# The opening of a fused wavelet, attention and FFN kernel: compact band tables, another order of transfers, one normalisation on VectorE

### What does this kernel compute?

```python
# x (32, 256, 256); two low-pass wavelet levels along the tokens: 256 -> 131 -> 69
h = two_level_filter(x, h0)                        # stride 2, 8 taps, zero padding
h = h + attention(layernorm(h))                    # 16 heads of 16, causal, W (768, 256), bias
def ffn(y):                                        # 256 -> 1024 -> 256
    z = bit_linear(y, w1)                          # act: 127/max|row|, rounded; weights: sign-like by mean|w|
    z = silu(depthwise_conv1d(z, conv_w) + conv_b) # 3 taps along the tokens
    return bit_linear(z, w2)
out = h + ffn(layernorm(h))                        # (32, 69, 256)
```

### What does the change do?

The band tables hold a row of taps once (N + 2 columns) where they held it twice, and the tile has 128 partitions: rows 66 to 127 are zeros that VectorE writes, 64 rows come through SyncE's queue and the last two through ScalarE's. The constants (`early`) move to SyncE's queue behind x0 and x1, followed by the q/k weights, then x2 and x3. The products of a constant read a constant of the program and no longer wait for VectorE. VectorE normalises batch 1 in one operation behind the statistics of batch 2; ScalarE makes the `rows` copies instead of VectorE. TensorE takes the product of x2 before it turns batch 0, and that of x3 behind turning batch 1.

```diff
-BANDS = 704
+BANDS = N + 2 + 2 * T
+UNPADDED = 64
-        fb = sb("fb", [HALF1, BANDS])
-        f1 = fb[:, 0:2 * N].rearrange("p (b n) -> p b n", n=N)
-        f2 = fb[:, 2 * N:2 * N + 2 * T].rearrange("p (b t) -> p b t", t=T)
+        fb = sb("fb", [P, BANDS])
+        f1 = fb[:, 0:N + 2]
+        f2 = fb[:, N + 2:BANDS].rearrange("p (b t) -> p b t", t=T)
...
         def _(sp):
-            sp.dma_start(fb[:], bands).then_inc(c_taps, 16)
-            for j in range(B):
+            sp.dma_start(fb[0:UNPADDED], bands[0:UNPADDED]).then_inc(c_taps, 16)
+            for j in range(2):
                 sp.dma_start(xin[:, j], x[j].rearrange("(p c) d -> p c d", c=2)).then_inc(x_in[j], 16)
+            sp.dma_start(small[:], early).then_inc(c_early, 16)
             sp.dma_start(wqk[:], wqkT.rearrange("(c p) n -> p c n", p=P)).then_inc(c_wqk, 16)
+            for j in range(2, B):
+                sp.dma_start(xin[:, j], x[j].rearrange("(p c) d -> p c d", c=2)).then_inc(x_in[j], 16)
...
-                    pe.matmul(bank[at], idle[:].broadcast_to((P, P)), idle[:].broadcast_to((P, 512)), start=True, stop=True, skip_group_check=True)
+                    pe.matmul(bank[at], nc.const_aps.tensor(1.0, (P, P), BF16), nc.const_aps.tensor(1.0, (P, 512), BF16), start=True,
+                              stop=True, skip_group_check=True)
...
             def turn_xn(j):
-                pe.wait_ge(xn_done, j + 1)
+                if j == 1:
+                    pe.wait_ge(xn_dve, 1)
+                else:
+                    pe.wait_ge(xn_done, (1, 0, 2, 3)[j])
...
-            pe.wait_ge(c_fill, 1)
             keep_clock(WARM, 6)
-            pe.wait_ge(c_taps, 16)
+            pe.wait_ge(c_taps, 32)
             for c in range(2):
                 for b in range(2):
-                    mm = pe.matmul(bank[7][:, c * 2 * T:(c + 1) * 2 * T], f1[:, b, c:N:2], f2[:, b].unsqueeze(1).broadcast_to((HALF1, 2, T)),
+                    mm = pe.matmul(bank[7][:, c * 2 * T:(c + 1) * 2 * T], f1[:, 2 * b + c:2 * b + c + N - 1:2], f2[:, b].unsqueeze(1).broadcast_to((P, 2, T)),
                                    start=b == 0, stop=b == 1)
             mm.then_inc(TT_pe, 1)
             keep_clock(1, 6)
             pe.wait_ge(TT_done, 1)
-            for j in range(B):
-                tokens(j)
+            tokens(0)
+            tokens(1)
+            keep_clock(1, 6)
+            tokens(2)
             pe.wait_ge(c_early, 16)
-            keep_clock(2, 6)
             turn_xn(0)
             keep_clock(1, 6)
             turn_xn(1)
-            keep_clock(1, 6)
+            tokens(3)
             pe.wait_ge(c_wqk, 16)
...
-            act.dma_start(small[:], early).then_inc(c_early, 16)
-            act.wait_ge(c_fill, 2)
+            act.wait_ge(c_pad, 1)
+            act.dma_start(fb[UNPADDED:HALF1], bands[UNPADDED:HALF1]).then_inc(c_taps, 16)
+            act.wait_ge(c_fill, 1)
...
             act.wait_ge(c_early, 16)
+            act.copy(rows[:, 0:9 * T].rearrange("p (n t) -> p n t", t=T), idf[0:T, 0:T].unsqueeze(1).broadcast_to((T, 9, T))).then_inc(c_cast, 1)
+            act.copy(rows[:, 9 * T:10 * T], idf[0:T, 0:T]).then_inc(c_cast, 1)
             first_norm(0)
-            first_norm(1)
             keep_xT(0)
             keep_xT(1)
             first_norm(2)
...
-            dve.memset(idle[:], 1.0).then_inc(c_fill, 1)
+            dve.memset(fb[UNPADDED:P], 0.0).then_inc(c_pad, 1)
             dve.memset(ones[:], 1.0).then_inc(c_fill, 1)
-            dve.wait_ge(c_early, 16)
-            dve.tensor_copy(rows[:, 0:9 * T].rearrange("p (n t) -> p n t", t=T),
-                            idf[0:T, 0:T].unsqueeze(1).broadcast_to((T, 9, T))).then_inc(c_cast, 1)
-            dve.tensor_copy(rows[:, 9 * T:10 * T], idf[0:T, 0:T]).then_inc(c_cast, 1)
             first_stats(0)
             first_stats(1)
             first_shift(0)
             first_stats(2)
-            first_shift(1)
+            dve.wait_ge(y_rstd, 2)
+            dve.tensor_scalar(xn[:, 1], bank[1][0:T, 0:C], y_mv[:, 1, 0:1], y_rs[:, 1:2], ALU.subtract, ALU.mult).then_inc(xn_dve, 1)
             first_stats(3)
             first_shift(2)
             first_shift(3)
```

More of the change, by code:

```diff
@@ L78, in build @@
         ones = sb("ones", [P, P])
-        idle = sb("idle", [P, 1], BF16)
         half = sb("half", [T, B])
@@ L147, in build @@
         out_saved = sem("out_saved")
-        c_fill, c_half, c_cast, c_v = sem("c_fill"), sem("c_half"), sem("c_cast"), sem("c_v")
+        c_pad, c_fill, c_half, c_cast, c_causal, c_v = sem("c_pad"), sem("c_fill"), sem("c_half"), sem("c_cast"), sem("c_causal"), sem("c_v")
         TT_pe, TT_done = sem("TT_pe"), sem("TT_done")
@@ L154, in build @@
         y_pe, y_shift, y_stat, y_mean = sem("y_pe"), sem("y_shift"), sem("y_stat"), sem("y_mean")
-        y_var, y_rstd, xn_done, y_bias = sem("y_var"), sem("y_rstd"), sem("xn_done"), sem("y_bias")
+        y_var, y_rstd, xn_done, xn_dve, y_bias = sem("y_var"), sem("y_rstd"), sem("xn_done"), sem("xn_dve"), sem("y_bias")
         xT_pe, xT_done, qk_pe, q_kept, k_kept = sem("xT_pe"), sem("xT_done"), sem("qk_pe"), sem("q_kept"), sem("k_kept")
@@ L408, in _ @@
             turn_xn(3)
-            pe.wait_ge(c_cast, 3)
+            pe.wait_ge(c_cast, 2)
+            pe.wait_ge(c_causal, 1)
             scores(0)
@@ L475, in first_norm @@
             def first_norm(j):
-                act.wait_ge(y_shift, j + 1)
+                act.wait_ge(y_shift, j + 1 if j == 0 else j)
                 act.activation(xn[:, j], bank[j][0:T, 0:C], ACT.Identity, bias=y_sh[:, j:j + 1], scale=y_rs[:, j:j + 1]).then_inc(xn_done, 1)
@@ L840, in _ @@
             dve.wait_ge(c_late, 16)
-            dve.tensor_copy(causal[:], big[0:T, CAUSAL:CAUSAL + T]).then_inc(c_cast, 1)
-            add_bias(2, 3)
+            dve.tensor_copy(causal[:], big[0:T, CAUSAL:CAUSAL + T]).then_inc(c_causal, 1)
+            add_bias(2, 2)
             fill(0)
-            add_bias(3, 4)
+            add_bias(3, 3)
             fill(1)
-            add_bias(0, 4)
-            add_bias(1, 4)
+            add_bias(0, 3)
+            add_bias(1, 3)
             absolute()
@@ L1006 @@
     bands = np.zeros((HALF1, BANDS), np.float32)
-    bands[:, :2 * N] = taps[0, TAP1 + TAPS - 2 - 2 * L1 + 4 * at + 2 * rows + np.arange(N)].reshape(HALF1, 2 * N)
-    bands[:, 2 * N:2 * N + 2 * T] = taps[1 + rows, TAP2 - (HALF1 - 1) + at + np.arange(T)].reshape(HALF1, 2 * T)
+    bands[:, :N + 2] = taps[0, TAP1 + TAPS - 2 - 2 * L1 + 4 * at[:, 0] + np.arange(N + 2)]
+    bands[:, N + 2:] = taps[1 + rows, TAP2 - (HALF1 - 1) + at + np.arange(T)].reshape(HALF1, 2 * T)
     bqk = b[:2 * C].reshape(2, NT, P).transpose(2, 1, 0).reshape(P, 4)
```

### Where does the old version spend its time?

How to read it: one execution, slowest core, us unless ns; L and a number is a source line. 1 busy time by engine, 2 the same in 40 slices (tenths; PEclk the granted TensorE clock), 3 DMA queues, 4 the chain that set the end, 5 groups by cost and what they waited for, 6 DMA issues and landing times.

```text
span 74.5 us, 1500 instructions; the slowest of 8 cores (72.7 to 74.5 us)
## 1 busy us (share of the span) xinstructions
PE 65.7 (88%) x546; PEld 49.4 (66%) x546; DVE 52.0 (70%) x150; ACT 36.9 (49%) x83; POOL 25.2 (34%) x40
## 2 busy tenths in 40 slices
PE   4999999899999999999999999959889989578620
PEld 2385564899968889889678667827677665165500
DVE  1040267599900557799997599999987999999740
ACT  3401007960629972453099637997869873204000
POOL 7800036295498000302032035143222125902500
PEclk9999999999999999999999999999999999999999
DMA  1899999982000000000000000000000000000033
GB/s 14 270 134 273 295 303 315 353 315 83 0 0 0 0 0 9 0 0 4 0 0 9 0 4 0 0 0 0 0 9 0 0 0 0 0 0 0 1 75 76
DMA packets 3137, 4.74 MB, mean 64 GB/s; under 512 B 229, under 2 KB 2041, under 8 KB 3131
## 3 DMA queue, kind: packets, MB, share of 16 engines
q1 hardware_dynamic: 2892, 4.49, 21.1%
q10 hardware_dynamic: 239, 0.16, 0.9%
HBM read 4.37 MB, written 0.28 MB: 62 GB/s over the span
## 4 chain that ended last, share of the span: by engine, by line
PE 59%; DVE 29%; issue 4%; ACT 3%; POOL 1%; DVEq 1%
PE pair L275 14%; PE pair L223 7%; PE pair L229 7%; PE pair L247 5%; PE pair L290 5%; PE pair L255 5%; DVE sl L774 4%; PE pair L345 3%; DVE hq L817 3%; PE pair L303 3%; PE pair L273 3%; DVE sl L778 2%; PE pair L390 2%; DVE sl L788 2%; DVE u L810 2%
## 5 line engine op out<-in xcount | busy, mean ns | idle before, releaser
L223 PE MATMUL pair<-idle 128*128 128x512 bf16 x48 | 16.6, 428 | 0.9 <-DVE idle L825 0.9
L345 PE MATMUL pair<-xdT,w 128*128 128x138 f32 x64 | 10.8, 291 | 1.8 <-DVE sl L778 0.9
L275 PE MATMUL pair<-k,qblk 128*128 128x69 f32 x80 | 12.3, 288 | 0.0
L345 PEld LDWEIGHTS pair<-xdT,w 128*128 128x128 f32 x64 | 9.3, 190 | 4.0 <-DVE sl L778 2.3
L275 PEld LDWEIGHTS pair<-k,qblk 128*128 128x128 f32 x80 | 11.6, 192 | 0.0
L950 POOL TENSOR_TENSOR qblk<-q,small 128x552 f32<-128x552 f32 x6 | 7.5, 1274 | 3.2 <-ACT q L490 3.2
L697 DVE TENSOR_REDUCE mx<-pair 128x5 f32<-128x345 f32 x8 | 4.1, 510 | 5.8 <-PE pair L275 5.8
L529 ACT ACTIVATE sl<-pair,small,taps_w 128x138 f32<-128x138 f32 x16 | 7.2, 461 | 1.6 <-PE pair L345 1.6
L273 PE MATMUL pair<-causal,rows 69*128 69x69 bf16 x40 | 7.9, 198 | 0.0
L223 PEld LDWEIGHTS pair<-idle 128*128 128x128 bf16 x48 | 4.9, 107 | 4.3 <-issue 1.6
L958 POOL TENSOR_TENSOR h<-att,yb 69x256 f32<-69x256 f32 x4 | 2.9, 722 | 13.3 <-DVE att L714 13.2
(11 more groups left out here) (92 smaller groups left out, 124.3 us busy)
## 6 DMA issues: line engine op xcount, KB each, us to landing
xin<-in_x SPq DMA_DIRECT2D x4, 256.0 KB, 6.4
w<-in_w1T SPq DMA_DIRECT2D x1, 1024.0 KB, 11.1
w<-in_w2T SPq DMA_DIRECT2D x1, 1024.0 KB, 12.8
wqk<-in_wqkT SPq DMA_DIRECT2D x1, 512.0 KB, 7.9
wv<-in_wvT SPq DMA_DIRECT2D x1, 256.0 KB, 8.4
fb<-in_bands SPq DMA_DIRECT2D x1, 181.5 KB
big<-in_late SPq DMA_DIRECT2D x1, 162.5 KB, 7.8
out<-res SPq DMA_DIRECT2D x1, 128.0 KB
```

The lines of the kernel that those rows point to most:

```text
L223: pe.matmul(bank[at], idle[:].broadcast_to((P, P)), idle[:].broadcast_to((P, 512)), start=True, stop=True, skip_group_check=True)
L275: mm = pe.matmul(bk[:, c * T:(c + 1) * T], qblk[:, m, j, c * P:(c + 1) * P], k[:, m, tok(j)], start=False, stop=c == QC - 1, skip_group_ch ...
L345: mm = pe.matmul(bank[FFN_BANKS[n % len(FFN_BANKS)]][:, 0:width(g)], w1[:, c, m * P:(m + 1) * P], xdT[:, c, toks(g)], start=c == 0, stop=c ...
```

### What were the times without the change?

| | |
|---|---|
| time, median of 3 runs | 76.75 us (76.74 to 76.76) |
| profiled execution | 76.43 us, span of its slowest core (core 1) 74.5 us |
| spans of the cores | 72.9, 74.5, 73.0, 73.3, 73.2, 72.7, 72.8, 73.2 us |
| busy on core 1 | TensorE 65.7 us (88%), VectorE 52.0 (70%), ScalarE 36.9 (49%), GpSimd 25.2 (34%) |
| chain that ended last | TensorE 59%, VectorE 29%, issue 4%, ScalarE 3% |

### What was expected?

It took the beginning to be bound by TensorE's own order: q's first copy 1.4 us later, less about 0.4 that vanish and 0.3 for timed against profiled runs, +0.7, so 77.45 us, range 76.2 to 78.2.

### Faster or slower?

Run time went up by 4.8%.

The changed kernel takes 80.44 us (median of 4 runs, 80.31 to 81.64) where the kernel before takes 76.75 (76.67 to 76.76): the ratio is 1.048, 95% interval 1.045 to 1.050, a loss of 3.7 us. The forecast was 77.45 us with a range of 76.2 to 78.2. The profiled execution took 81.64 us; its cores span 76.5 to 79.7 us. The executions of one kernel differ by up to some 2 us, by whether single cores run part of the beginning at the lower clock, so each time here is the median of all timed executions, with their range.

A forecast was written before the change was run, and what follows sets the result against it.

The forecast's parts named there:

- The direction: Whole kernel: slower, with x2 behind 512 KB of weights and serial steps after it; chances slower 0.56, faster 0.35, same 0.09.
- When x2 lands: Start of the kernel, transfer queue: x2, at about 8.6 us before, would land at 9.5 us behind the q/k weights.
- The allowance: Transfer queue ahead of x2: 0.3 us for the bands and some balance, taken off x2's estimated landing.
- The serial chain: From x2's landing to q's first copy: all steps in series, 6.05 us, so that copy starts at 15.55 us.
- From q's first copy to the end: Scores onward: a delay reaches the end nearly one for one, but about 0.4 of the 1.4 us vanish.
- The clock: Beginning, TensorE: full rate perhaps sooner through the padded band product, up to 1.2 us gained on core 1; no fall named.
- The second hole: Between projections and scores: no idle TensorE named, only q's copies of batches 0 and 1 late, first at 15.55 us.
- The bands: Beginning: 77 KB less to transfer, and perhaps core 1's slow stretch gone, up to 1.2 us.

### Why was the prediction wrong: right path, but the clock did not stay up?

**The main cause.** The scores can begin when ScalarE starts to copy q (q's first copy). The change makes that copy late, since x2 waits in the queue and more steps follow it in series, and it leaves TensorE without work in the beginning, twice over. In the traced execution its granted clock then fell to half on seven of eight cores, on six of them in the chain ahead of q's first copy. Either of two parts of the change is enough for most of the loss: the q/k weights ahead of x2 and x3, and the product of x3 behind the turning of batch 1. With both put back, and all the rest of the change kept, the kernel took 75.33 us, 1.4 less than the kernel before, and no core's clock fell; with only the weights put back 79.87, with only x3's product put back 79.11, with neither 80.44.

**The 3.7 us as a sum of spans.** A core's span runs from its first to its last instruction. Three terms:
- Waiting and serial order, the clock left out: the one core of the changed kernel that kept its clock through the beginning spans 76.5 us; most cores of the kernel before span 73.0. That is +3.5 us. Some 2 us of it are the late x2 (cores that keep their clock span 74.1 to 74.7 with the weights put back), the rest is the serial order (with x3's product put back too, x2's product to q's first copy takes 4.5 us instead of 5.9).
- The fall of the clock, and a still later x2 on the slowest cores: in three of the four timed executions of the changed kernel the slowest core spans 78.4 to 78.6 us, so +1.9 over 76.5. How much of this is the clock, the timed executions don't show. In the traced one (79.7 us) 1.0 of the 3.2 us over 76.5 is x2's landing and 1.9 the same chain of steps at half clock.
- The slow beginning of some cores of the kernel before is rarer: -1.7, from 74.7 for its slowest cores to 73.0. The compact, padded bands with the constant operand alone made the kernel before 1.5 us faster (75.14 against 76.66).

3.5 + 1.9 - 1.7 = 3.7 us.

**The direction: right.** The prediction said slower, since x2 would land behind 512 KB of weights and the rest would follow in series. Both were seen: x2's product waits for its transfer on all eight cores, for 1.1 to 3.1 us.

**When x2 lands: sized too small.** It was put at 9.5 us: 8.6 before plus 1.7 for the weights, less 0.8 for smaller bands and a better balance of the queue. Its product started at 9.6 to 11.4 us. The plain sum of 8.6 and 1.7, 10.3, is the middle of the eight cores. The allowance had no ground: with the weights put back x2 lands at 7.7 to 8.6 us, just as in the kernel before. The Trainium skill, "DMA: Bandwidth & Descriptors", section "Queues, rings and completion order", says that each DMA engine takes the descriptors of a ring in order; the later landing behind the weights (9.6 to 11.4 us instead of 7.7 to 8.6) agrees. The slowest of eight cores sets the time, and its landing (11.4), not a typical one, belonged in the sum: 1.9 us were missing.

**The serial chain: right with the clock up.** From x2's landing to q's first copy the sum of row durations gave 6.05 us. With the clock up the trace shows 5.89 (10.39 to 16.28).

**From q's first copy to the end: one for one.** The prediction said so, but then let 0.4 us of the delay vanish, because the scores had waited for TensorE anyway. Nothing vanished. With no fall of the clock behind q's first copy, cores end 60.2 to 60.4 us after that copy, in the kernel before and in the changed one alike. This gives a short rule for this kernel: whatever moves q's first copy on the slowest core moves the time.

**The clock: the step that failed.** All terms were taken from rows at full clock, and the sum had no term for what a hole does to the rows behind it. On the slowest core TensorE waited 3.06 us for x2; the granted clock was 1.00 before and 0.50 from 10.5 to past 20 us. The chain from x2's landing to q's first copy took 7.77 us there instead of 5.89. The Trainium skill, "TensorE: Matmul & The Clock Gate", section "HAM oscillation — how this bites in real kernels", tells of a kernel in which waits for transfers let the clock fall and the work behind them starts slow; this trace agrees, in a hole of 3.1 us ahead of 7.8 us of slowed chain. The prediction did name the clock, but only as something that could rise earlier. So q's first copy, forecast at 15.55 us, started at 19.15 on that core. Its span, 79.7 us, is 4.2 above the 75.5 that the forecast stands for (74.5 plus 1.4 less 0.4): 1.9 by the landing, 1.7 by the chain, 0.4 that did not vanish, and 0.2 behind the copy. A core can be hit without it: one had its q at 15.49 us, as forecast, and still spans 77.5 us, since its clock fell at 19 us, in the scores.

**The second hole: not seen.** The prediction counted the late copies of q as delay, not as time in which TensorE stands empty. With the weights put back, every core still idles 0.85 us between projections and scores, and on four of eight the clock falls at 17.5 to 18.2 us, in the middle of the scores; these span 75.8 to 78.1 us where the others span 74.1 to 74.7. That is why putting the weights back alone won only 0.6 us. With x3's product put back as well the hole is gone, and so are the falls.

**The bands: right as a possibility, missing in the sum.** The gain of up to 1.2 us on the slow core was named and not counted; it measured 1.5 us by itself.

**What stays open.** Why one core's clock falls and another's, with the same holes, does not is not explained by these runs, nor which piece of the bands' part takes the slow beginning away.

### What carries over to other kernels?

Before moving a transfer or a product, look for the holes that the new order leaves in TensorE, and price the rows behind each hole at half clock as well as at full; where TensorE worked back to back behind it, the fall of the clock behind holes of 0.85 to 1.03 us cost a core 3.2 to 3.4 us. An idle product that fills a hole can itself delay the real one: here by up to 1.8 us. Two changes of order can hide each other: here they cost 3.8 and 4.5 us alone, and whichever comes second adds only 0.6 or 1.3, so undoing one shows nearly nothing; undo both before judging either. Weights that nothing waits for belong behind the data that starts the chain.

### What did the runs show of the hardware that was not expected?

- Filling one hole with idle products made the kernel slower, 82.55 us against 80.44. In the traced executions the fall of the clock moved from 10 to 17 us, where TensorE was partly waiting, to 18.6 to 25.6 us, where it had work all the time; there it cost 3.2 us.
- The clock stays low long after work returns: on the slowest core of the changed kernel from 10.5 to past 20 us, although it had products to do without a pause from 15 us on (busy 2.00 of 2.00 us in each window from 15 to 21). Its last 3 us cost nearly nothing: another core, with q's first copy at the same 19.1 us, had its clock back at 17.8 us and ended only 0.2 us sooner.
- Of 20 timed executions of the kernel before, 19 have one to four cores that span 74.5 to 75.1 us, and took 76.4 to 77.0 us; one has none, and took 74.86. In the traced one the products of x take 5.02 us on such a core and 3.7 to 4.0 on the others, and the granted clock of the records reads 1.00 for both from the start. So the level at the very beginning is better read from durations.
